# One core, a gated cross-attention block with routed experts: order of the first mix and the last value products, and the gated output bias by accumulating transfers

### Which function is being tuned?

```python
def xattn(queries, keys, values, ...):          # queries = layernorm(x), keys = values = ctx
    corr = jnp.fft.irfft(q_fft * jnp.conj(k_fft), n=L, axis=-1)
    top_k = int(1 * math.log(L))                # 6
    mean_value = corr.mean(axis=(1, 2))
    _, index = jax.lax.top_k(mean_value.mean(axis=0), top_k)
    tmp_corr = jax.nn.softmax(mean_value[:, index], axis=-1)
    agg = jnp.zeros_like(v)
    for i in range(top_k):
        rolled = jnp.take(v, (pos + index[i]) % L, axis=-1)
        agg = agg + rolled * tmp_corr[:, i][:, None, None, None]
    return agg.transpose(0, 3, 1, 2).reshape(B, L, D) @ Wo.T + bo
...
x = x + jnp.tanh(g_xattn[0]) * xattn(_layernorm(x), ctx_1024, ctx_1024, ...)
x = x + jnp.tanh(g_ffn[0]) * ffn(_layernorm(x), ...)   # 2 shared experts, 8 routed, top 2
```

### Which lines change?

The first mix stands behind six of the eight value products instead of behind all, and waits for the first batch's values alone; the last two products follow it. The evacuations of batches 2 and 3 move behind the first circulant and behind the second row update, and pieces of the weight split move with them. The product for the bias (`valuebias`) moves ahead of the last band. Before, each mix began with a matmul of ones and a scaled bias, to put the bias into the bank; now VectorE multiplies the bias by the gate once, and GpSimd's queue adds it to the rows of each batch with one accumulating transfer, which reads one bias row for each of the four row tiles. The row update of a batch waits for its transfer. The second mix uses banks 4 and 5, the first banks 2 and 3.

```diff
--- before.py
+++ after.py
@@ -131,7 +131,6 @@
         csum = r5[:, small5:small5 + KD * B].rearrange("p (k b) -> p k b", k=KD)
         bvb = r5[:, small5 + 8:small5 + 8 + KD * P].rearrange("p (k m) -> p k m", k=KD)
         craw = r6[:, 0:B * L].rearrange("p (b j) -> p b j", b=B)
-        bobs = region(1)[:, 2 * KD * 6 * P:2 * KD * 6 * P + B * D].rearrange("p (b d) -> p b d", b=B)
         circ = r5[:, 0:B * SKEW].rearrange("p (b j) -> p b j", b=B)
         o6 = B * L
         ubias = r6[:, o6:o6 + D]
@@ -160,7 +159,7 @@
         tot, rep, pen, cm = (rows[:, i] for i in range(4))
         crow = hf[0:B, :]
         sml = gates[0:B, 4:8]
-        gplus, gminus, spread, diag = sums[:, 0:4], sums[:, 4:8], sums[:, 8:12], sums[0:B, 12:16]
+        gplus, gminus, diag = sums[:, 0:4], sums[:, 4:8], sums[0:B, 12:16]
         top8 = rstd[0:B, 0:2, :].rearrange("p a b -> p (a b)")
 
         rtf = rt[:, :].bitcast(F32)
@@ -207,7 +206,7 @@
         names = ("x_in0 x_in1 x_in2 x_in3 w_in w2_in b_in ctx_in0 ctx_in1 ctx_in2 ctx_in3 bvb_ready small_in const_ready prod_done wkq_ready zbias_done zbias_ready v1_done wvo_done ubias_done wvo_ready "
                  "z_done z_taken xn_first xn_ready xnt_done xnt_taken band_done band_taken u_done u_taken csum_done "
                  "band_out0 band_out1 band_out2 band_out3 skew_in0 skew_in1 skew_in2 skew_in3 gsum_done chain crow_ready crow_out circ_ready mix_done x2_ready "
-                 "sb_ready circ_in0 circ_in1 circ_in2 circ_in3 gb_ready norm_req z_half xnt_half band_half u_half xnt_more exp_req diag_ready sums_done sums_ready bobs_ready gate_done "
+                 "sb_ready circ_in0 circ_in1 circ_in2 circ_in3 gb_ready norm_req z_half xnt_half band_half u_half xnt_more exp_req diag_ready sums_done res_in0 res_in1 res_in2 res_in3 gate_done "
                  "rstd_req pool_chain newton_done norm_lead norm_first norm_ready yn_out0 yn_out1 xt_done xt_high xt_taken scaled base_done raw_done sig_req "
                  "sig_done disp_req disp_done slots_ready place_ready table_ready tok_clear tok_out tok_in "
                  "piece_in0 piece_in1 piece_in2 piece_in3 piece_in4 piece_in5 piece_in6 piece_in7 piece_high piece_low "
@@ -221,6 +220,7 @@
         piece_in = [s.piece_in0, s.piece_in1, s.piece_in2, s.piece_in3, s.piece_in4, s.piece_in5, s.piece_in6, s.piece_in7]
         band_out = [s.band_out0, s.band_out1, s.band_out2, s.band_out3]
         ctx_in = [s.ctx_in0, s.ctx_in1, s.ctx_in2, s.ctx_in3]
+        res_in = [s.res_in0, s.res_in1, s.res_in2, s.res_in3]
         circ_in = [s.circ_in0, s.circ_in1, s.circ_in2, s.circ_in3]
         skew_in = [s.skew_in0, s.skew_in1, s.skew_in2, s.skew_in3]
         yn_out = [s.yn_out0, s.yn_out1]
@@ -277,7 +277,12 @@
 
         def mixbank(b):
 
-            return (4, 6, 2, 6)[b]
+            return (2, 4, 2, 6)[b]
+
+        def lagged(b, j, w):
+
+            a = craw[:, b, :]
+            return bass.AP(a.tensor, a.offset + L - 1 - j, [a.ap[0], [-1, w]])
 
         def combines(m):
 
@@ -484,11 +489,11 @@
             for b in range(1, B):
                 normalised(b)
 
-
             pool.wait_ge(s.gb_ready, 1)
-            pool.wait_ge(s.sums_ready, 1)
             for b in range(B):
-                pool.tensor_scalar(bobs[:, b, :], bob, spread[:, b:b + 1], 2.0 / P, ALU.mult, ALU.mult).then_inc(s.bobs_ready, 1)
+                tb = slice(b * TB, (b + 1) * TB)
+                pool.dma_start(xres[:, tb, :], bob.rearrange("p (a d) -> p a d", a=1).to_broadcast([P, TB, D]),
+                               accum_op=ALU.add).then_inc(res_in[b], 16)
             pool.wait_ge(s.norm_lead, 2)
             pool.wait_ge(s.norm_first, 2)
             store(0)
@@ -635,6 +640,7 @@
                 xntjob(2 * b + 1)
                 if b:
                     bandjob(b - 1)
+            valuebias()
             bandjob(B - 1)
 
             keybias()
@@ -653,30 +659,26 @@
             for b in range(B - 1):
                 gsumjob(b)
             gsumjob(B - 1).then_inc(s.gsum_done, 1)
-            valuebias()
-
-            for q in range(NT // 2):
+
+            for q in range(6):
                 ujob(q)
                 if q == 4:
                     softmaxsums()
 
             def mixjob(b):
 
-                if b < 2:
-                    pe.wait_ge(s.u_taken, 2 * B)
-                    pe.wait_ge(s.const_ready, 4)
-                elif b == 3:
-                    pe.wait_ge(s.x2_ready, TB * 2)
+                pe.wait_ge(s.u_taken, 2 * (b + 1))
+                if b == 1:
+                    pe.wait_ge(s.u_taken, 2 * 3)
+                elif b == 2:
+                    pe.wait_ge(s.x2_ready, TB)
                 bank = mixbank(b)
-                pe.wait_ge(s.bobs_ready, b + 1)
-                mm(ps[:, bank, :], ones, bobs[:, b:b + 1, :].to_broadcast([P, 2, D]),
-                   start=True, stop=False, skip_group_check=True)
                 for h in range(2):
                     u01, u0, u1 = (u[:, b * TB + 2 * h + m:b * TB + 2 * h + e, :] for m, e in ((0, 2), (0, 1), (1, 2)))
                     c1, c0 = (circ[:, b, (2 * h + j) * P:(2 * h + j + 1) * P] for j in range(2))
                     c1n = circ[:, b, 4 * P:5 * P] if h else c1
                     pe.wait_ge(s.circ_ready, 3 * b + 1 + 2 * h)
-                    mm(ps[:, bank + h, :], c0, u01.rearrange("p n d -> p (n d)"), start=h > 0, stop=False, skip_group_check=True)
+                    mm(ps[:, bank + h, :], c0, u01.rearrange("p n d -> p (n d)"), start=True, stop=False, skip_group_check=True)
                     mm(ps[:, bank + h, 0:D], c1, u1.rearrange("p n d -> p (n d)"), start=False, stop=False, skip_group_check=True)
                     mm(ps[:, bank + h, D:2 * D], c1n, u0.rearrange("p n d -> p (n d)"), start=False, stop=True,
                        skip_group_check=True).then_inc(s.mix_done, 1)
@@ -746,7 +748,7 @@
                 for t in range(TB):
                     if opens and t % 2 == 0:
                         if m == 0:
-                            pe.wait_ge(s.x2_ready, TB)
+                            pe.wait_ge(s.x2_ready, TB * 2)
                         elif m == UNITS_A:
                             pe.wait_ge(s.yr_taken, TILES + CR)
                         else:
@@ -772,6 +774,8 @@
                 last.then_inc(s.t_done, 1)
 
             mixjob(0)
+            for q in range(6, NT // 2):
+                ujob(q)
             mixjob(1)
             xtpair(0, 0)
             xtpair(0, 1)
@@ -959,13 +963,13 @@
             uhalf(0)
             act.wait_ge(s.exp_req, 1)
             act.activation(crow[:, P - 1:SKEW - 1], cm, ACT.Exp, bias=sml[:, 1:2], scale=1.0 / D, accum_out=sml[:, 2:3]).then_inc(s.crow_ready, 1)
+            for p in range(RING, RING + SHORT):
+                high(p)
             uhalf(1)
             uhalf(2)
-            for p in range(RING, RING + SHORT):
+            for p in range(RING + SHORT, FRONT):
                 high(p)
             uhalf(3)
-            for p in range(RING + SHORT, FRONT):
-                high(p)
 
             act.activation(gates[:, 10:11], gates[:, 3:4], ACT.Gelu)
 
@@ -1197,6 +1201,9 @@
             v.wait_ge(s.gate_done, 1)
             v.tensor_scalar(gates[:, 0:1], gates[:, 3:4], 1.0 / (SC * SC), None, ALU.mult)
             link(v.tensor_scalar(gates[:, 1:2], gates[:, 3:4], 1.0 / SC, None, ALU.mult))
+            v.wait_ge(s.ubias_done, 1)
+            link(v.tensor_tensor(bob, bob, ps[:, 7, 0:D], ALU.add))
+            v.tensor_scalar(bob, bob, gates[:, 2:3], None, ALU.mult).then_inc(s.gb_ready, 1)
             v.wait_ge(s.const_ready, 4)
             link(v.tensor_reduce(selE, identf[:, :].rearrange("p (n e) -> p e n", e=NE), AX, ALU.add))
             link(v.tensor_tensor(trine, tri[:, :].rearrange("p (n e) -> p n e", e=NE),
@@ -1213,34 +1220,26 @@
             link(v.scalar_tensor_tensor(out=cm, in0=rep, scalar=1e30, in1=ps[0:B, 0, :], op0=ALU.subtract, op1=ALU.min))
             link(v.reduce_max(sml[:, 3:4], cm, AX))
             v.tensor_scalar(sml[:, 1:2], sml[:, 3:4], -1.0 / D, None, ALU.mult).then_inc(s.exp_req, 1)
-            v.wait_ge(s.ubias_done, 1)
-            v.tensor_tensor(bob, bob, ps[:, 7, 0:D], ALU.add).then_inc(s.gb_ready, 1)
             uevac(0)
             v.wait_ge(s.crow_ready, 2)
             v.tensor_scalar(diag, identf[0:B, 0:B], sml[:, 2:3], None, ALU.mult).then_inc(s.diag_ready, 1)
+            for p in range(RING, RING + SHORT):
+                low(p)
             uevac(1)
             v.wait_ge(s.sums_done, 1)
-            v.tensor_copy(spread, ps[:, 1, 4:4 + B]).then_inc(s.sums_ready, 1)
             link(v.reciprocal(gplus, ps[:, 1, 4:4 + B]))
             link(v.tensor_scalar(gplus, gplus, gates[:, 2:3], 0.5, ALU.mult, ALU.mult))
             link(v.tensor_scalar(gminus, gplus, -1.0, None, ALU.mult))
-            for p in range(RING, RING + 2):
-                low(p)
-            uevac(2)
-            uevac(3)
 
```

(25 more changed lines are left out.)

### What does the profiler show before the change?

How to read it: one execution, slowest core, us unless ns; L and a number is a source line. 1 busy time by engine, 2 the same in 40 slices (tenths; PEclk the granted TensorE clock), 3 DMA queues, 4 the chain that set the end, 5 groups by cost and what they waited for, 6 DMA issues and landing times.

```text
span 499.7 us, 10538 instructions
## 1 busy us (share of the span) xinstructions
PE 472.8 (95%) x3702; PEld 364.9 (73%) x3702; DVE 267.5 (54%) x594; ACT 262.5 (53%) x517; POOL 158.5 (32%) x266
## 2 busy tenths in 40 slices
PE   5999988999989999999999999999999999999892
PEld 4567664566756666668998989898998989886572
DVE  3865779976459998756333232323233333315654
ACT  1547151357546888876545554546555555535430
POOL 2560010188600687632112021121121020007772
PEclk9999998999989999999999999999999999999997
DMA  7923632224311487451011111111111111012444
GB/s 219 367 84 102 199 126 77 85 63 110 124 44 45 147 276 227 126 176 55 22 54 54 54 35 54 54 45 56 51 44 45 54 43 36 31 44 88 145 148 126
DMA packets 31824, 49.14 MB, mean 98 GB/s; under 512 B 5916, under 2 KB 16188, under 8 KB 31776
## 3 DMA queue, kind: packets, MB, share of 16 engines
q1 hardware_dynamic: 25040, 36.85, 23.0%
q0 software_dynamic: 5072, 11.47, 7.9%
q10 hardware_dynamic: 1664, 0.15, 0.3%
HBM read 37.79 MB, written 10.66 MB: 97 GB/s over the span
## 4 chain that ended last, share of the span: by engine, by line
PE 76%; DVE 12%; DMA 3%; ACT 3%; issue 2%; POOL 2%; SPq 0%; POOLq 0%; ACTq 0%; DVEq 0%
PE ps L835 20%; PE ps L818 19%; PE ps L736 12%; PE ps L756 11%; PE ps L627 3%; PE ps L610 3%; DVE hs L1281 2%; PE ps L771 2%; ACT hs L990 2%; DVE xres L1423 2%; PE ps L581 1%; POOL rt L528 1%; DMA xres<-in_x 1%; PE ps L679 1%; DVE wr L1159 1%
## 5 line engine op out<-in xcount | busy, mean ns | idle before, releaser
L1281 DVE SCALAR_TENSOR_TENSOR hs<-ps,hs 128x512 f16<-128x512 f32 (+1 forms) x156 | 100.2, 643 | 191.5 <-ACT hs L990 191.3
L987 ACT ACTIVATE ps<-ps 128x512 f32<-128x512 f32 (+1 forms) x156 | 85.1, 546 | 107.9 <-PE ps L736 61.1
L818 PE MATMUL ps<-rt,wr 128*128 128x256 f16 (+1 forms) x1104 | 117.3, 256 | 1.7 <-DVE rt L1449 1.3
L835 PE MATMUL ps<-wr,hs 128*128 x936 | 116.6, 273 | 0.0
L990 ACT ACTIVATE hs<-ps 128x512 f16<-128x512 f32 (+1 forms) x156 | 87.2, 559 | 55.3 <-PE ps L835 49.4
L818 PEld LDWEIGHTS ps<-rt,wr 128*128 x1104 | 94.6, 98 | 14.1 <-issue 4.2
L835 PEld LDWEIGHTS ps<-wr,hs 128*128 128x128 f16 x936 | 90.3, 98 | 10.0
L520 POOL DMA_INDIRECT rt<-yn_d,gidx x39 | 37.7, 965 | 159.2 <-PE ps L771 151.5
L508 POOL DMA_INDIRECT tok_d<-tok,place x32 | 36.9, 1153 | 41.2 <-DVE place L1380 31.7
L756 PE MATMUL ps<-wr,hs 128*128 128x256 f16 x384 | 48.0, 275 | 0.5 <-DVE xres L1423 0.5
L756 PE MATMUL ps<-ws,hs 128*128 128x256 f16 x384 | 46.4, 273 | 1.7 <-DVE xres L1423 1.3
(11 more groups left out here) (224 smaller groups left out, 429.3 us busy)
## 6 DMA issues: line engine op xcount, KB each, us to landing
stage<-in_W SPq DMA_DIRECT2D x48, 256.0 KB, 3.1
wr<-in_W SPq DMA_DIRECT2D x32, 256.0 KB, 3.9
yslot_d<-stage SPq DMA_DIRECT2D x16, 256.0 KB, 2.1
xres<-in_x SPq DMA_DIRECT2D x4, 512.0 KB, 10.3
wr<-in_ctxT SPq DMA_DIRECT2D x4, 512.0 KB, 10.8
yn_d<-wr POOLq DMA_DIRECT2D x4, 512.0 KB, 3.5
out_y<-xres SPq DMA_DIRECT2D x3, 512.0 KB, 3.5
band_d<-wr SPq DMA_DIRECT2D x4, 320.0 KB, 2.2
```

The source lines that it names most:

```text
L818: last = mm(ps[:, n % RH, f * cols:(f + 1) * cols], wtile(w, a, k, (FU * g + f) * P, P), xst[:, j % RR, c, k, 0:cols], start=(m == 0), sto ...
L835: last = mm(ps[:, YBANK + j % RR, h * D:(h + 1) * D], hs[:, n % RH, a, f * cols + h * P:f * cols + (h + 1) * P], vtile(w, c, FU * g + f), ...
L987: act.activation(ps[:, n % RH, 0:cols], ps[:, n % RH, 0:cols], ACT.Gelu, scale=1.0 / (SC * SC)).then_inc(s.g_ready, 1)
L1281: v.scalar_tensor_tensor(out=hs[:, n % RH, 1, 0:cols], in0=ps[:, n % RH, 0:cols], scalar=SC, in1=hs[:, n % RH, 0, 0:cols], op0=ALU.mult, o ...
```

### How long did it take before?

| | |
|---|---|
| time, median of 3 runs | 501.15 us (499.98 to 502.63) |
| time of the profiled execution | 501.43 us, its span in the profile 499.7 us |
| PE (TensorE) busy | 472.8 us, 95% of the span |
| DVE (VectorE) busy | 267.5 us, 54% |
| ACT (ScalarE) busy | 262.5 us, 53% |
| POOL (GpSimd) busy | 158.5 us, 32% |
| chain that ended last | PE 76%, DVE 12%, DMA 3%, ACT 3%, issue 2%, POOL 2% |
| mean granted clock of TensorE | 0.986 of full speed |

### What did the forecast say?

TensorE was taken to bound the kernel around the change. Gains of 3.4 + 2.0 + 2.25 = 7.7 us at most, less 1 and 1.5, gave 5.2 us net: 496.0 us, range 492.5 to 500.0 us.

### Did it help?

Run time went up by 0.55%.

Over 20 runs each the changed kernel takes 504.21 us (500.95 to 505.86) and the kernel before 500.91 us (498.66 to 502.65): a ratio of 1.0055, with an interval of 1.0036 to 1.0075. It is slower, by about 3 us, where 5 us less had been forecast. The profiled execution took 501.36 us, so it is one of the quicker ones.

A forecast was written before the change was run, and what follows sets the result against it.

The forecast's parts named there:

- the price of that contention: Softmax rows on their way through memory: transfers sharing the DMA engines may hold them by 1 to 2 us; 1.5 us subtracted.
- the first mix at 65 to 67 us: Start of the first mix, just behind the sixth value product, once softmax row loads issued from 60.99 us return after 3.6 us.
- The accumulation: Four accumulating transfers of 512 KB each: twice a plain store's 3.4 us, 28 us in all from about 50 us on.
- The mechanism of the order and of the removed matmuls: On TensorE, mixing before the last two value products removes waits, and dropping bias matmuls saves time: 7.7 us at most.
- the sum without contention: Net gain before the DMA delay is subtracted: 7.7 us at most, less 1 us for TensorE waiting on VectorE.
- the bias matmuls: Four broadcast bias matmul pairs, one ahead of each mix, removed at 0.86 us each: 3.4 us of TensorE.
- the two waits: TensorE waits removed: 2.00 us before the first mix, for value evacuation, and 2.25 us before the first transposes, for second normalisation.
- new waits on VectorE: TensorE waits about 1 us for VectorE ahead of the fourth mix and the third up-projection; 1 us subtracted.
- The strongest way to a slower kernel: Accumulation at a quarter of plain rate or worse starves softmax rows, second normalisation 8 to 10 us late: about 504 us; slower 0.07.

### Why was the prediction wrong?

It was foreseen that the kernel would become 5 us faster, to 496.0 us; it became about 3 us slower, 504.21 us against 500.91 us.

**The main cause** is that the four accumulating transfers fill the DMA engines just while the softmax row goes to memory and comes back, and the first mix can't start without that row. With the transfers left out (and the bias with them), and all else as changed, the kernel took 492.27 us: they cost 12 us by the medians, or 11.3 us if each kernel is taken against the kernel before that was measured beside it (3.3 us above 500.91 us, 8.0 us below 500.28 us). With the same transfers, but three of the four held until the row was back, it took 494.64 us. In the changed kernel's trace TensorE idles for 8.16 us ahead of the first mix, which starts at 73.18 us; without the transfers it starts at 65.08 us and no idle time is shown. The 8.1 us divide in two, by the timelines of these two kernels:

- The second part of the row's store was issued at 63.25 instead of 59.97 us: 3.3 us. SyncE's queue was still issuing weight loads, at 1.51 us each instead of 0.33 us, and came free at 62.01 us, 2.1 us after the row was there; the issue of the store's first part took 1.15 instead of 0.33 us, and the row itself came 0.4 us later.
- From there to the issue of the loads back it took 69.31 - 63.25 = 6.1 us, instead of 61.21 - 59.97 = 1.2 us: 4.8 us. The store is one of 8 KB and one of 2 KB; the loads back took 4.0 us instead of 3.9 us. The store stands in SyncE's queue behind 1 MB of weight loads, and by the trace's packets it moves only when these run out, at 68.60 us. So it was the late weight loads that held it, and not its own size: with plain copies for the transfers it waited from 61.10 to 64.37 us behind these loads, though GpSimd's queue had almost nothing left to move. That the store would be free of the delay if it were issued ahead of the weight loads was not tried.

TensorE also ran at the lower of its two clock levels behind the long idle time: the first half of the first mix took 76.40 - 73.18 = 3.2 us instead of 66.88 - 65.08 = 1.8 us, 1.4 us more. At the unit that follows the first accumulation into the rows the changed kernel was 123.52 - 114.34 = 9.2 us behind the one without the transfers. The rest of the 12 us stands in no trace that was taken (see the open end below).

**The step that failed** is the price of that contention. The prediction expected the transfers to hold the softmax row by 1 to 2 us, put 1.5 us for it into its sum, and had the first mix at 65 to 67 us. Measured were 8.1 us at the first mix, 1.4 us of lower clock behind it, and 12 us of the kernel's time. The prediction had seen the right resource and the right victim. It had even been too pessimistic on when the transfers would be through (28 us from 50 us on; the last one landed at about 72 us, 19.0 us after its issue), and had judged them by whether each would be there for its own row update, which they were. What wasn't asked was what else stands in the same engines between 50 and 72 us, in which order, and how much slack it has: the row's store stood behind 1 MB of weight loads, and it had lost its slack by the same change, since the first mix had moved ahead to where the row just came in.

The Trainium skill, "DMA: Bandwidth & Descriptors", section "Issuing engines are not separate DMA queues", says that DMAs started by ScalarE, SyncE or GpSimd all run on the same 16 DMA engines and interleave. The trace agrees: with the transfers on GpSimd's queue, SyncE's issue of a weight load took 1.51 us instead of 0.33 us, and such a load landed after 9.5 us instead of 4.7 us.

**The accumulation** was estimated at twice the time of a plain store. As plain copies the same 2.10 MB occupied 25.1% of the engines from 50 to 74 us, as accumulation 58.7%: 2.3 times, close to the estimate. With plain copies the kernel took 497.78 us, so of the 12 us, 5.5 come from any transfer of that size at that time and 6.4 from accumulating.

**What was right.** The mechanism of the order and of the removed matmuls was right and its size too small. Without the transfers the kernel was 8.0 us faster than before (492.27 against 500.28 us), where the sum without contention had been 7.7 - 1 = 6.7 us: 7.7 us for the bias matmuls and the two waits, less 1 us for new waits on VectorE. The order alone, with bias matmuls, gave 5.5 us (494.82 us). The removed bias matmuls gave 494.82 - 492.27 = 2.6 us of their 3.4 us.

**What the sum had missed, in both directions.** In the trace of the kernel before, the stall of 2.25 us ahead of the transposes was followed by a stretch in which TensorE was granted the lower of its two clock levels, 1.2 instead of 2.4 GHz:

```profile
82.31 1.18 PE L697 MATMUL ps<-identf,wr 128*128 128x128 f32 x8 [2.25 <-DVE wr L1264]
83.29 1.92 PE L672 MATMUL ps<-wr,rt 128*128 128x512 f32 x2
85.30 1.75 PE L679 MATMUL ps<-wr 128*128 128x512 f32 x2
```

Either of the two lower pairs takes 1.02 us at the full clock, so 0.9 + 0.7 = 1.6 us more hung on this stall; in the new order without the transfers the stall was gone and the granted clock from 74 to 86 us was 1.00. Against that stands a wait of 1.92 us near 104 us (without the transfers; 1.88 us at 113 us in the changed kernel), which the prediction didn't have. The change puts the last four pieces of the second shared expert's weight split behind the first units of the feed-forward part; ScalarE may not begin the next expert's pieces before all of these are done, and waits in front of its other work. ScalarE's timeline in the changed kernel:

```profile
110.11 0.63 ACT L938 ACTIVATE wr<-stage 128x512 f16<-128x512 f32 x1 [2.34 <-DVE ws L1163]
110.65 1.05 ACT L986 CAST xt<-ps 128x512 f16<-128x512 f32 x2
```

The copy of the transposed rows (L986) stands behind that wait, VectorE's part behind it, and TensorE's next up-projection behind that. This cause is read from the program and the traces; no run moved these pieces back. So the sum reads 3.4 (bias matmuls) + 2.0 + 2.25 (the two waits) + 1.6 (clock) - 1.9 = 7.4 us, and by the traces the unit that follows the first accumulation into the rows began 121.88 - 114.34 = 7.5 us earlier without the transfers than in the kernel before. The waits of about 1 us that had been foreseen ahead of the fourth mix and the third up-projection came to 0.20 us there.

**The strongest way to a slower kernel** had been named: transfers that starve the softmax row, with 504 us. It had been tied to an accumulation at a quarter of the plain rate or worse. That rate didn't come: by the engines' time the accumulation took 2.3 times a plain copy, and the four transfers, which ran together, were through 21.4 us after the first was issued, 5.4 us for each, against 3.4 us for a plain store of the same size (the 13.7 us of a single landing include the others). The starving came without it, and it was enough: the second normalisation's transposes started 85.02 - 75.74 = 9.3 us later than without the transfers, where 8 to 10 us had been named, and the kernel took 504.21 us. So the size was right and the condition wrong. The row updates were late only because the mixes were, none by its own transfer. The case was given a chance of at most 0.07, too little for a stage in which the change itself took the slack away.

**What stays open:** the profiled execution of the changed kernel, 501.36 us, was 2.8 us below its median. Of its 20 executions the 13 above 504 us had a mean granted clock of 0.979 to 0.982, the others 0.983 to 0.986. A part of this is by chance: TensorE waits 1.99 us before the routing in three traces alike, and runs at the lower clock behind it in the kernel before (from 140 to 150 us: 0.83) and without the transfers (from 128 to 140 us: 0.86), but not in the changed kernel's first trace (1.00). The lead of 9.2 us that the kernel without the transfers had over the changed one shrank by that to 151.02 - 143.50 = 7.5 us. A second trace of the changed kernel, at 503.77 us, shows the same stall with the first mix at 74.80 us; its 2.4 us more are 1.2 us of an earlier wait, 0.4 us for the row and 0.75 us at the lower clock. Where the executions above 504 us lose their time no trace shows.

### What carries over to other kernels?

When a change moves an operation ahead to the point where its input just arrives, that input's whole way, the smallest store and its place in the queue included, has become critical, and every transfer that is added at that time is to be weighed against it, not only against its own deadline. Work that is taken off the bounding engine and given to DMA should be issued when nothing small and urgent is in flight: here a wait ahead of three of four transfers was worth 9.6 us (504.21 to 494.64 us). A stall of TensorE can cost more than its length, when the matmuls behind it run at the lower clock (1.4 us more behind 8.16 us of idle time, 1.6 us more behind 2.25 us), but not each did: behind the 1.99 us before the routing the clock fell in two traces of three.

### What did the runs show of the hardware?

- Accumulating transfers within the on-chip memory took 2.3 times the DMA engines' time of plain copies with the same source and amount (58.7% against 25.1% of 24 us for 2.10 MB) and went in 2112 packets where the plain ones had 576.
- Transfers queued by GpSimd slowed the issue of SyncE's: the issue of a 256 KB load took 1.51 us (median) instead of 0.33 us, and those of an 8 KB and a 2 KB store 1.15 and 0.87 us instead of 0.33 and 0.26 us. With plain copies instead of accumulating transfers the two stores' issues took 0.33 and 0.26 us again.
- A 2 KB store issued behind four 256 KB loads on SyncE's queue began to move only as these ran out: 4.5 us after the end of its issue in the changed kernel (64.12 to 68.60 us), 3.0 us with plain copies (61.36 to 64.37 us), 0.5 us without the transfers (60.23 to 60.70 us).
- After 8.16 us without work on TensorE a pair of matmuls that takes 1.02 us took 2.04 us, and after 3.54 us (with plain copies) 2.05 us. After 2.25 us of idle time in the kernel before, the transposes took 1.18 us and the pair behind them 1.92 us; after 2.00 us there, and after 1.40 us with three transfers held, the pair took 1.12 and 1.10 us, as it did with no idle time shown (1.10 us, without the transfers).
